# Routing tables of a two-layer cross-attention and mixture-of-experts kernel: other order, float16 one-hots, offset reads in other places

## What was changed

The counts of each expert are summed ahead of the ranks and have a semaphore of their own. A slot's tile is found by rounding instead of by comparisons with all tile starts. One-hots and their operands are float16, with the batch innermost. In layer 1 the choice is made on the logits, and the softmax weights are computed behind the tables. The normalized rows are stored twice in DRAM, one copy for each choice, so that a slot's value is its row number. TensorE reads 4 of the 21 offsets when the table is ready, 8 behind the inverse matmuls, and the other 9 one by one behind the turns of rows 2 to 10 in phase 0. Some constants get a semaphore of their own, and two buffers move.

```diff
+READ_FIRST, READ_THEN = 4, 8
+
+ROUND = 1.5 * 2.0 ** 23
+MID = (SLOTS - 1) / 2
...
-        xn_dram = nc.dram_tensor("normal_rows", [NTOK, D], F32, kind="Internal").ap()
+        xn_dram = nc.dram_tensor("normal_rows", [TOPK * NTOK, D], F32, kind="Internal").ap()
...
-            sp.dma_start(xn_dram.rearrange("(b t) d -> t b d", b=B), xn[:]).then_inc(S("xn_out"), 16)
+            for k in range(TOPK):
+                sp.dma_start(xn_dram[k * NTOK:(k + 1) * NTOK, :].rearrange("(b t) d -> t b d", b=B), xn[:]
+                             ).then_inc(S("xn_out"), 16)
...
-                sp.dma_start(xn_dram[b * T:(b + 1) * T, :], xn[:, b, :]).then_inc(S("xn_out"), 16)
+                sp.dma_start(xn_dram.rearrange("(k b t) d -> b t k d", k=TOPK, b=B)[b],
+                             xn[:, b:b + 1, :].to_broadcast([T, TOPK, D])).then_inc(S("xn_out"), 16)
...
                 pe.wait_ge(S("mask_ready"), lay + 1)
+                for b in range(B):
+                    last = pe.matmul(pb[3][0:T, 0:E], ones16[:], msk[:, b, :], start=(b == 0),
+                                     stop=(b == B - 1))
+                last.then_inc(S("count_ps"), 1)
                 rank = pb[2][0:T, 0:B * E]
-                pe.matmul(rank, lower16[:], m1h[:].rearrange("p b e -> p (b e)"), start=True, stop=False)
+                pe.matmul(rank, lower16[:], mh[:, 0, :, :].rearrange("p b e -> p (b e)"), start=True, stop=False)
                 for b in range(B - 1):
                     later = B - 1 - b
                     pe.matmul(pb[2][0:T, (b + 1) * E:B * E].rearrange("p (b e) -> p b e", e=E), ones16[:],
                               msk[:, b:b + 1, :].to_broadcast([T, later, E]), start=False, stop=False)
-                pe.matmul(rank, lower16[:], m2h[:].rearrange("p b e -> p (b e)"), start=False, stop=True)
-                for b in range(B):
-                    last = pe.matmul(pb[3][0:T, 0:E], ones16[:], msk[:, b, :], start=(b == 0),
-                                     stop=(b == B - 1))
-                last.then_inc(S("rank_ps"), 1)
+                pe.matmul(rank, lower16[:], mh[:, 1, :, :].rearrange("p b e -> p (b e)"), start=False, stop=True
+                          ).then_inc(S("rank_ps"), 1)
                 if lay == 0:
                     for n in range(4 * B - 4, 4 * B):
                         piece(n)
+                pe.wait_ge(S("te_ready"), lay + 1)
+                for s in range(READ_FIRST):
+                    pe.reg_load(expert_at[s], te[0:1, s:s + 1])
                 for k in range(TOPK):
                     pe.wait_ge(S("hot_ready"), TOPK * lay + k + 1)
-                    for n in range(k * B, (k + 1) * B):
-                        last = pe.matmul(pb[1][:, 0:TILES], hot_p[:, n, :], ids[:, n, :],
-                                         start=(n == 0), stop=(n == KB - 1))
+                    for b in range(B):
+                        last = pe.matmul(pb[1][:, 0:TILES], hot_p[:, k, :, b], ids[:, :, k * B + b],
+                                         start=(k == 0 and b == 0), stop=(k == TOPK - 1 and b == B - 1))
                 last.then_inc(S("inverse_ps"), 1)
-
-            expert_at = [pe.alloc_register(f"expert_at{s}") for s in range(TILES)]
+                for s in range(READ_FIRST, READ_FIRST + READ_THEN):
+                    pe.reg_load(expert_at[s], te[0:1, s:s + 1])
             def experts(lay):
-                pe.wait_ge(S("te_ready"), lay + 1)
-                for s in range(TILES):
-                    pe.reg_load(expert_at[s], te[0:1, s:s + 1])
...
+                    at = READ_FIRST + READ_THEN + s - 2
+                    if s >= 2 and at < TILES:
+                        pe.reg_load(expert_at[at], te[0:1, at:at + 1])
...
                     nc.scalar.activation(pv, lv, ACT.Exp).then_inc(S("act_out"), 1)
+                    nc.scalar.activation(cc[:], cl[:], ACT.Exp).then_inc(S("act_out"), 1)
                     return
...
-                else:
-                    ch(nc.vector.tensor_reduce(rr[:], la[:], AX.X, ALU.max))
-                    nc.vector.tensor_tensor(la[:], la[:], over_e(rr), ALU.subtract).then_inc(a_in, 1)
-                    dve.wait_ge(a_out, 5 + 9 + 1)
-                    ch(nc.vector.tensor_reduce(rr[:], pi[:], AX.X, ALU.add))
-                    ch(nc.vector.reciprocal(rl[:], rr[:]))
-                    ch(nc.vector.tensor_tensor(pi[:], pi[:], over_e(rl), ALU.mult))
                 if lay == 0:
                     ch(nc.vector.scalar_tensor_tensor(pi[:], pi[:], 2.0 ** -126, pi[:], ALU.is_ge, ALU.mult))
-                    ch(nc.vector.tensor_copy(wtop[:, 0, :, :], pi[:, :, 0:TOPK].rearrange("p b k -> p k b")))
-
-                for k, hot in enumerate((m1h, m2h)):
+                value, rest = (pi, la) if lay == 0 else (la, pi)
+                for k in range(TOPK):
+                    source = rest if k else value
                     top = rr[:] if lay == 0 else wtop[:, 1, k, :]
-                    ch(nc.vector.tensor_reduce(top, pi[:], AX.X, ALU.max))
-                    ch(nc.vector.tensor_tensor(tmp[:], pi[:], top.unsqueeze(2).to_broadcast([T, B, E]),
+                    ch(nc.vector.tensor_reduce(top, source[:], AX.X, ALU.max))
+                    ch(nc.vector.tensor_tensor(tmp[:], source[:], top.unsqueeze(2).to_broadcast([T, B, E]),
                                                ALU.is_equal))
                     ch(nc.vector.tensor_tensor(tmp[:], tmp[:], iota_e[:], ALU.mult))
                     ch(nc.vector.tensor_reduce(rl[:], tmp[:], AX.X, ALU.min))
-                    ch(nc.vector.tensor_tensor(hot[:], iota_e[:], over_e(rl), ALU.is_equal))
+                    ch(nc.vector.tensor_tensor(mh[:, k, :, :], iota_e[:], over_e(rl), ALU.is_equal))
                     if k == 0:
-                        ch(nc.vector.scalar_tensor_tensor(pi[:], hot[:], -2.0, pi[:], ALU.mult, ALU.add))
-                nc.vector.tensor_tensor(msk[:], m1h[:], m2h[:], ALU.add).then_inc(S("mask_ready"), 1)
-                dve.wait_ge(S("rank_ps"), lay + 1)
-                ch(nc.vector.tensor_copy(cl[:], pb[3][0:T, 0:E]))
-
-                ch(nc.vector.tensor_tensor(kcmp[:], cl[:].unsqueeze(2).to_broadcast([T, E, CPE]), kgrid[:],
+                        ch(nc.vector.scalar_tensor_tensor(rest[:], mh[:, 0, :, :], -2.0 if lay == 0 else -1e30,
+                                                          value[:], ALU.mult, ALU.add))
+                nc.vector.tensor_tensor(msk[:], mh[:, 0, :, :], mh[:, 1, :, :], ALU.add
+                                        ).then_inc(S("mask_ready"), 1)
+                dve.wait_ge(S("count_ps"), lay + 1)
+
+                ch(nc.vector.tensor_tensor(kcmp[:], pb[3][0:T, 0:E].unsqueeze(2).to_broadcast([T, E, CPE]), kgrid[:],
                                            ALU.is_gt))
                 ch(nc.vector.tensor_reduce(nt[:], kcmp[:], AX.X, ALU.add))
                 ch(nc.vector.tensor_tensor(tcmp[:], nt[:].unsqueeze(1).to_broadcast([T, E, E]), tri[:], ALU.mult))
                 ch(nc.vector.tensor_reduce(tb[:], tcmp[:], AX.X, ALU.add))
-                ch(nc.vector.tensor_tensor(tend[:], tb[:], nt[:], ALU.add))
-
-                ch(nc.vector.tensor_tensor(scmp[:], tend[:].unsqueeze(1).to_broadcast([T, TILES, E]), sgrid[:],
+
+                ch(nc.vector.tensor_tensor(scmp[:], tb[:].unsqueeze(1).to_broadcast([T, TILES, E]), sgrid[:],
                                            ALU.is_le))
                 ch(nc.vector.tensor_reduce(tef[:], scmp[:], AX.X, ALU.add))
-                ch(nc.vector.tensor_scalar(tef[:], tef[:], E - 1.0, float(EW), ALU.min, ALU.mult))
-                nc.vector.tensor_copy(te[:], tef[:]).then_inc(S("te_ready"), 1)
-
-                ch(nc.vector.tensor_scalar(tb[:], tb[:], float(SLOTS), None, ALU.mult))
-                ch(nc.vector.tensor_tensor(slotv[:], pb[2][0:T, 0:B * E].rearrange("p (b e) -> p b e", e=E),
-                                           over_b(tb[:]), ALU.add))
-                for k, hot in enumerate((m1h, m2h)):
-                    ch(nc.vector.tensor_tensor(tmp[:], slotv[:], hot[:], ALU.mult))
-                    ch(nc.vector.tensor_reduce(sf[:, k, :], tmp[:], AX.X, ALU.add))
-                slots = sf[:].rearrange("p k b -> p (k b)")
-                ch(nc.vector.tensor_tensor(past, slots.unsqueeze(2).to_broadcast([T, KB, TILES + 1]),
-                                           tgrid[:].unsqueeze(1).to_broadcast([T, KB, TILES + 1]), ALU.is_ge))
-                ch(nc.vector.tensor_tensor(hot_t, past[:, :, 0:TILES], past[:, :, 1:TILES + 1], ALU.subtract))
-                ch(nc.vector.tensor_tensor(ids, hot_t, idf[:].rearrange("p k b -> p (k b)").unsqueeze(2)
-                                           .to_broadcast([T, KB, TILES]), ALU.mult))
-                ch(nc.vector.tensor_reduce(cnt[:], past, AX.X, ALU.add))
-                ch(nc.vector.scalar_tensor_tensor(cnt[:], cnt[:], -float(SLOTS), slots, ALU.mult, ALU.add))
```

(81 more changed lines are left out.)

## What the kernel has to compute

```python
x = x + xattn0(layernorm(x), ctx, ctx)
x = x + ffn0(layernorm(x))        # pi = sinkhorn(-(xf @ gate_W.T)); top_idx = top_k(pi, 2)
                                  # out += y[top_idx[:, k], n] * pi[:, k:k+1]
x = x + xattn1(layernorm(x), ctx, ctx)   # 16 heads of 16
x = x + ffn1(layernorm(x))        # probs = softmax(x @ router_w.T); topk_w, sel = top_k(probs, 2)
# an expert: y = (silu(x @ Wg.T) * (x @ Wu.T)) @ Wd.T
```

## Where the time went without the edit

| | |
|---|---|
| median of 3 runs | 701.98 us (700.47 to 702.91) |
| profiled execution | 705.11 us, span 703.4 us |
| granted TensorE clock, mean | 0.84 |
| TensorE matmul busy | 555.7 us (79%) |
| VectorE busy | 446.8 us (64%) |
| ScalarE busy | 306.6 us (44%) |
| GpSimd busy | 146.8 us (21%) |
| chain that ended last | TensorE 64%, VectorE 19%, issue 7%, DMA 4%, ScalarE 4% |

### Profiler output for the unedited kernel

One profiled execution on the slowest core, in us unless ns is written; L12 is line 12 of the kernel. 1 busy time (PEld: TensorE's weight loads), 2 busy tenths in 40 slices (PEclk: granted clock), 3 DMA queues, 4 the chain that ended last, 5 costly groups with the idle time before them and its releaser, 6 DMA issues.

```text
span 703.4 us, 13541 instructions
## 1 busy us (share of the span) xinstructions
PE 555.7 (79%) x4057; PEld 388.3 (55%) x4057; DVE 446.8 (64%) x1205; ACT 306.6 (44%) x726; POOL 146.8 (21%) x171
## 2 busy tenths in 40 slices
PE   3857668784399999999995699898898516999990
PEld 2646554343266666666663477676676313665660
DVE  1584845565177688788785456878877273775454
ACT  0433445452287655554552024434445304784230
POOL 2011020001720000000465222222221007301441
PEclk9975655556599999999998557989999857999996
DMA  9461414456654344345363921312222023730116
GB/s 232 154 217 50 177 53 159 144 174 194 216 135 147 118 140 138 129 138 179 128 220 118 206 81 34 97 52 87 88 89 85 17 87 98 201 131 16 61 61 180
DMA packets 34078, 88.47 MB, mean 126 GB/s; under 512 B 4648, under 2 KB 21744, under 8 KB 33856
## 3 DMA queue, kind: packets, MB, share of 16 engines
q1 hardware_dynamic: 29984, 76.63, 34.6%
q0 software_dynamic: 4032, 11.02, 5.2%
HBM read 68.62 MB, written 20.55 MB: 127 GB/s over the span
## 4 chain that ended last, share of the span: by engine, by line
PE 64%; DVE 19%; issue 7%; DMA 4%; ACT 4%; POOL 1%; SPq 1%; DVEq 0%; ACTq 0%; POOLq 0%
PE bank L726 23%; PE bank L749 11%; PE bank L802 6%; DVE region L1454 5%; PE bank L737 4%; PE bank L630 2%; PE bank L866 2%; PE bank L698 1%; DMA region<-normal_rows,gi 1%; PE bank L840 1%; PE bank L591 1%; PE bank L822 1%; PE bank L851 1%; PE bank L580 1%; PE bank L653 1%
## 5 line engine op out<-in xcount | busy, mean ns | idle before, releaser
L726 PE MATMUL bank<-whi,region 128*128 x504 | 172.1, 384 | 1.2 <-DVE region L1331 1.2
L1149 DVE SCALAR_TENSOR_TENSOR wlo<-stage,whi 128x768 f16<-128x768 f32 (+1 forms) x96 | 91.3, 958 | 20.5 <-ACT whi L913 20.1
L726 PE MATMUL bank<-wlo,region 128*128 x252 | 96.7, 384 | 0.0
L1027 ACT ACTIVATE sg<-bank 128x256 f32<-128x256 f32 x126 | 48.3, 383 | 105.0 <-PE bank L726 104.4
L513 POOL DMA_INDIRECT token_results<-region,si x42 | 48.4, 1153 | 216.8 <-DVE region L1362 215.6
L1348 DVE SCALAR_TENSOR_TENSOR hh<-bank,sg 128x256 f32<-128x256 f32 x126 | 53.3, 423 | 60.5 <-ACT sg L1027 54.1
L1070 ACT ACTIVATE region<-bank 125x336 f32<-125x336 f32 x128 | 54.9, 453 | 80.5 <-PE bank L851 78.7
L913 ACT ACTIVATE whi<-stage 128x768 f16<-128x768 f32 (+1 forms) x96 | 80.4, 846 | 10.7 <-DMA stage<-in_wst 10.7
L726 PEld LDWEIGHTS bank<-whi,region 128*128 128x128 f16 x504 | 49.8, 99 | 49.6 <-issue 4.0
L749 PE MATMUL bank<-whi,hThi 128*128 x252 | 68.8, 273 | 1.1 <-DVE hTlo L1354 0.9
L1454 DVE TENSOR_REDUCE region<-bank 112x1 f32<-112x375 f32 x128 | 65.1, 539 | 7.2 <-PE bank L840 6.6
(11 more groups left out here) (235 smaller groups left out, 901.3 us busy)
## 6 DMA issues: line engine op xcount, KB each, us to landing
stage<-in_wst SPq DMA_DIRECT2D x48, 768.0 KB, 4.0
values<-region SPq DMA_DIRECT2D x8, 750.0 KB
wlo<-keys SPq DMA_DIRECT2D x8, 750.0 KB, 10.9
region<-values SPq DMA_DIRECT2D x8, 750.0 KB
keys<-region SPq DMA_DIRECT2D x24, 187.5 KB
whi<-token_results SPq DMA_DIRECT2D x16, 224.0 KB, 5.3
region<-in_ctxT SPq DMA_DIRECT2D x8, 187.5 KB
region<-in_ctxN SPq DMA_DIRECT2D x8, 187.5 KB
```

The source lines that it names most:

```text
L726: last = pe.matmul(pb[par][:, :], st[:, s, k, :], mvg[:, w, ds(off + k * 2 * FC, 2 * FC)], start=(n == 0), stop=(n == 3 * KD - 1))
L1149: nc.vector.scalar_tensor_tensor(wlo[:, w, at], stage[:, v, half * (EW // 2):(half + 1) * (EW // 2)], WSCALE, whi[:, w, at], ALU.mult, ALU ...
```

## Timing with the edit

The edit saved 1.1% of the run time.

The changed kernel takes 693.85 us (median of 18 runs, 691.55 to 701.37), against 702.68 us for the kernel before in the same comparisons (18 runs, 700.38 to 710.06). The ratio is 0.989, with a 95% interval of 0.9865 to 0.9915. The medians differ by 8.8 us; by the ratio the gain is 7.7 us (6.0 to 9.5).

A forecast was written before the change was run, and what follows sets the result against it. Where the change acts, the prediction took latency as the bound: small VectorE instructions, two TensorE steps, a gather and register reads. Layer 1's 9.8 us plus layer 0's 4 to 10.5, less 0 to 6, gave 687 us, range 680 to 695.

The forecast's parts named there:

- the shorter chain: Layer 1, last logits to gather: moved, merged and float16 operations were to take 6.5 us out of the chain.
- reads that end before the rows land: Layer 1: with only eight reads behind the inverse (2.8 us), the 3.3 us of waiting after the rows go too.
- half the time per element: One-hots on VectorE, 2.44 us: float16 operands were to halve the time per element, so 1.0 us goes.
- code loading: Layer 0, 6.53 us idle after the rows: the alternative to slowed reads, under which the 6.5 us would not go.
- The nine spread reads: Nine reads per layer between matmuls: 18 times 0.35 us, 6.3 us lost if none hides behind queued gate matmuls.
- The strongest way to a slower kernel: Every spread read drains TensorE, costing about 1 us, and strided one-hot weights slow the inverse: 706 us; slower had chance 0.04.
- the low end of the sum: Whole kernel: the sum was 14 to 20 us saved, less 0 to 6 for spread reads.
- the layer 0 term: Layer 0: tables give about 4 us; the 6.5 us after the rows go if reads slowed by busy DMA: 4 to 10.5.

## Looking back

### Why the prediction was right in direction and too large

**The main cause of the gain** is layer 1's chain, which got 8.7 us shorter from the last logits to the first expert matmul (24.68 to 16.02 us). With the new tables and all 21 reads left in their old place it was 19.00 us, so the tables give 5.7 us there and the place of the reads 3.0 us. In layer 0 the same change gave 3.2 us from the last exponential of Sinkhorn to the first expert matmul (34.26 to 31.08), of which 0.5 us came with the tables alone and 2.7 us with the place of the reads. The kernel went from 702.68 to 693.85 us; by the ratio of 0.989 the gain is 7.7 us. About 15 us had been forecast.

**Layer 1 was sized well.** The forecast was 6.5 us from the shorter chain and 3.3 us from reads that end before the rows land, 9.8 us in all. Measured were 6.1 us up to the gather's row numbers (16.43 to 10.37 us behind the last logits) and 8.7 us at the first expert matmul. The float16 one-hots went from 1,221 to 687 ns for 1,024 elements, where half the time per element had been forecast. The Trainium skill, in "VectorE: DVE Perf Modes", section "Mode 2×_1P", says that with data of 16 bits, unit step and alignment to 4 bytes, tensor_tensor too gives two results per cycle. This case's rows agree: per element, between 336 and 1,024 elements, 1.04 ns (508 and 1,221 ns) became 0.52 ns (332 and 687 ns).

**The reads were diagnosed rightly.** The prediction took the idle time behind the rows in layer 0 for reads slowed there, and not for code loading. The trace has them as records: 0.30 us each in layer 1, and in layer 0 of the kernel before nine of 0.6 to 2.1 us and then twelve of 0.30 us. That the busy DMA is what slows them was not shown. The Trainium skill, in "DMA: Bandwidth & Descriptors", section "Latency and other measured facts", puts the floor of a `tensor_load` near 600 ns and does not say from which memory. The undisturbed loads here, from SBUF, took 295 to 310 ns, and the measurement decides.

**The nine spread reads cost nothing.** Up to 6.3 us were set against the gain. In phase 0 of layer 0 the gate matmuls of successive tiles start 2.39 us apart in both kernels (192.94, 195.33, 197.72 before; 191.79, 194.17, 196.56 after), although in the second a read stands between them: the read at 191.13 us, for one, ran while TensorE was busy with matmuls. The strongest way to a slower kernel, reads that drain TensorE, did not occur. Its other half, one-hot weights with a stride, cost little: with the new layout the 16 inverse matmuls of layer 0 took 1.14 us, where two groups of eight had taken 0.39 us each, at a granted clock of 0.50 in both. That the time came out inside the range of 680 to 695 us is in part luck: the low end of the sum, 8 us saved, held only with the whole charge for these reads, and in place of that charge came the shortfall in layer 0 and a remainder, both below.

**The step that failed is the layer 0 term.** It read: the tables give about 4 us, and the 6.5 us after the rows go, "4 to 10.5 us". It measured 3.2 us, 0.5 of it from the tables alone. The prediction took the chain of tables, gather and reads as the only thing that ends the wait there. It was not: the stores of keys and values to DRAM end it too. ScalarE waits for all of them before it writes turned rows, since both use the same buffer, and that wait was not in the sum. In the kernel before, the last of these stores landed at 183.03 us (the trace's last update of the semaphore that they raise), 29.5 us behind Sinkhorn's end, hidden behind reads that ended at about 185.9. In the three kernels where this landing came last of all, the first expert matmul started 1.1 us after it. So with the stores landing where they did, an estimate from these rows is that the stretch could fall to about 30.6 us, 3.7 us less than before, whatever the tables, the gather and the reads did.

- TensorE took its instructions in the order of the program. The four reads that were put ahead of the inverse fall in the stretch where a read takes 0.9 to 1.6 us, and they held the inverse for 4.42 us. VectorE had the one-hots ready at 166.81, 4 us earlier than before by the clock and 5.7 us earlier behind Sinkhorn's end (11.5 and not 17.2 us), so the tables themselves did what was forecast. TensorE had only finished the last key piece at 169.49, for which ScalarE had waited on a store until 168.07, and the inverse began at 173.92.
- With no read ahead of the inverse in layer 0 (four behind it, the others between the tiles) this stall was gone, and nothing was gained: the stretch became 34.08 us and the kernel 697.8 us (0.9917, interval 0.9884 to 0.995). The second tile of rows was turned from 178.79 us, but ScalarE waited until 185.38 us for the last stores of keys and values. With the last four key and value pieces moved behind the inverse as well, rows were turned at 175.89 us and the wait ended at 186.54 us.
- With no read ahead of the inverse and, besides, the last batch's stores left out, so that the kernel computes layer 1 on constants there, the stretch fell to 24.63 us and the kernel took 686.29 us (0.976, interval 0.9718 to 0.9802). Of the 9.5 us that the stretch lost against the same kernel with these stores, about 2.6 came with rows that were turned earlier (1.3 MB of traffic were gone too), and the rest with the end of the wait. That is about the gain that had been forecast, and it shows what had been missed: in these kernels the stores are the floor under layer 0's start when tables and gather are early. In the changed kernel itself the rows landed last, at 185.85 us, and the last store at 184.82 us, 29.5 us behind Sinkhorn's end as before the change, so the two limits stand about a microsecond apart.

**Rivals that fell.** Storing the rows once in layer 0 left the stretch at 30.83 us (31.08 with two copies): the extra 0.9 MB is not the cause, and the last store of keys and values landed 29.3 us behind Sinkhorn's end (29.5 with two copies). Holding the weight loads until rows had landed shortened the first tile's wait behind the inverse from 9.27 to 6.94 us, but the start stayed at 31.27 us, on the stores.

**What stays open.** The gains in the two stretches add up to 11.8 us, and the time fell by 8.8 us in the medians and by 7.7 by the ratio; the forecast of 15 us had nothing for such a remainder. With the reads in their old place the stretches shrank by 6.2 us and the time by 3.2 (703.33 to 700.15), so the remainder is there without the moved reads. Sinkhorn's end lies at 152.3 to 155.3 us in the seven changed kernels and at 153.55 before, so nothing is lost ahead of it on average. Between layer 0's first expert matmul and layer 1's last logits the profile before took 375.3 us and the seven others 372.7 to 376.3: at most 373.2 us where the granted clock there averaged 0.925 or 0.926, and at least 375.3 where it was 0.913 or 0.914. So that stretch varies by some 3 us from one run to another, and the gains in single profiles need not add up to a difference of medians. From layer 1's first expert matmul to the end all seven took 116.4 to 118.1 us, and the one profile of before 115.6: 0.8 to 2.5 us seem to be given back there, most of it behind the last scatter of results (15.65 us before, 16.1 to 17.4 after), and no run isolates it. Why an earlier gather makes the last stores land later (33.0 us behind Sinkhorn's end with no read ahead of the inverse, 29.5 in the changed kernel) was not isolated either; that they share the DMA is an inference.

### What to carry to other kernels

Before a chain is shortened, look for every wait that the first instruction behind it has, buffers included: the one that came last hides the others, and here the next one, a store that had to leave a shared buffer, landed 3 us ahead of the last read. That distance, and not the length of what is removed, bounds the gain. Work put into a waiting gap of an engine that goes by program order, as TensorE did here, is free only if it is over when the gap ends, so cost it by its duration in that very stretch. Where the same code runs twice in a kernel under different traffic, sum the two places apart.

### What the hardware showed that was not expected

A register read by TensorE's sequencer took 0.30 us or up to 2.1 us. The DMA's busy share alone does not tell which: in the changed kernel four reads took 0.9 to 1.6 us between 168 and 175 us at a share of 0.53, and reads took 0.30 us between 186 and 200 us at 0.51. The long reads fall where keys and values are being stored. In the three kernels whose reads went on that long, the first of a run of reads at 0.30 us began at 181.6 us (before), 183.3 us (changed) and 182.3 us (all behind the inverse), 1.4 to 1.9 us ahead of the landing of the last store (183.03, 184.82 and 184.21 us). With the weight loads held back the reads still took 0.4 to 1.6 us. In both kernels that read all 21 behind the inverse the first turn followed them at nearly the same distance from Sinkhorn's end, 32.5 us before the change and 32.0 us with the new tables, although the second began them 2.8 us earlier by that measure. What slows them was not isolated.
